# A transformer block on one core: the maximum of score tile 4 moved up on VectorE, one store moved back on ScalarE

### What is the reference?

```
h   = film(rmsnorm(x, norm1_w), cond, film1_w, film1_b)
Q, K, V = h @ q_w + q_b, h @ k_w + k_b, h @ v_w + v_b
attn = softmax(Q @ K.T * D ** -0.5)
x   = x + attn @ V @ proj_w + proj_b
h   = film(rmsnorm(x, norm2_w), cond, film2_w, film2_b)
out = x + gelu(h @ mlp_w1 + mlp_b1) @ mlp_w2 + mlp_b2
```

### Which lines change?

Two orders change, at tiles 3 and 4, and no instruction is added or taken away. On VectorE the row maximum and the bias of tile 4 come right behind those of tile 3, ahead of the turn of tile 3. On ScalarE the store of turned tile 3 comes behind the rounding of turned-back tile 1, and ahead of the exponential of tile 4.

```
                 if t >= LAG - 1:
                     crossed_hi(t - LAG + 1)
+                if t == LAG:
+                    store_turned(t - 1)
                 if 2 <= t < LAG:
                     store_turned(t - 1)
 ...
                 exp(t)
-                if t in (0, LAG - 1):
+                if t == 0:
                     store_turned(t)
...
                 if t == LAG - 1:
                     crossed_lo(0)
-                row_maximum(t)
+                if t != LAG:
+                    row_maximum(t)
+                if t == LAG - 1:
+                    row_maximum(LAG)
```

### What did one profiled run look like?

One profiled execution on the slowest core, in us unless ns is written; L12 is line 12 of the kernel. 1 busy time (PEld: TensorE's weight loads), 2 busy tenths in 40 slices (PEclk: granted clock), 3 DMA queues, 4 the chain that ended last, 5 costly groups with the idle time before them and its releaser, 6 DMA issues.

```text
span 225.7 us, 3509 instructions
## 1 busy us (share of the span) xinstructions
PE 219.8 (97%) x1284; PEld 191.9 (85%) x1284; DVE 149.0 (66%) x279; ACT 113.8 (50%) x217; POOL 73.1 (32%) x102
## 2 busy tenths in 40 slices
PE   6999999999999999999999999999999999999994
PEld 4888888888799999999999999888788878889994
DVE  1679667587999998899899962248524852445223
ACT  4386854254433366323477750584458445644440
POOL 1668752003356216554355235045004500200000
PEclk9999999999999999999999999999999999999999
DMA  6975001076566879664565560000600060002002
GB/s 188 343 262 190 0 18 30 3 247 219 187 204 217 263 241 259 199 206 151 184 205 182 190 205 7 0 0 31 227 24 0 28 219 35 0 0 94 3 0 93
DMA packets 17875, 29.08 MB, mean 129 GB/s; under 512 B 2113, under 2 KB 12097, under 8 KB 17730
## 3 DMA queue, kind: packets, MB, share of 16 engines
q1 hardware_dynamic: 15408, 20.47, 28.8%
q10 hardware_dynamic: 2450, 8.39, 10.1%
HBM read 16.79 MB, written 12.06 MB: 128 GB/s over the span
## 4 chain that ended last, share of the span: by engine, by line
PE 84%; DVE 8%; ACT 2%; issue 2%; POOL 2%; DMA 1%; ACTq 0%; POOLq 0%
PE psum L807 36%; PE psum L923 19%; PE psum L979 9%; PE psum L971 5%; PE psum L977 5%; PE psum L843 3%; DVE row_max L674 2%; PE psum L799 2%; ACT probs L443 2%; PE psum L837 1%; PE psum L875 1%; DVE x_rows L772 1%; DVE raw L694 1%; DVE probsT L699 1%; PE psum L866 1%
## 5 line engine op out<-in xcount | busy, mean ns | idle before, releaser
L753 DVE TENSOR_TENSOR G_all<-probs,G_all 128x512 fp32r<-128x512 f32 x32 | 22.4, 709 | 44.4 <-ACT G_all L519 44.4
L923 PEld LDWEIGHTS psum<-V_all,probsT 128*128 128x128 f32 x384 | 47.4, 188 | 2.1 <-DVE probsT L699 0.9
L807 PE MATMUL psum<-hT,w 128*128 128x512 f32 x192 | 49.1, 392 | 0.0
L923 PE MATMUL psum<-V_all,probsT 128*128 128x256 f32 x384 | 48.0, 281 | 0.4 <-DVE probsT L699 0.4
L807 PE MATMUL psum<-hT,G_all 128*128 128x512 f32 x192 | 46.5, 392 | 0.0
L519 ACT ACTIVATE probs<-psum,vcol 128x512 f32<-128x512 f32 x32 | 22.0, 689 | 45.0 <-PE psum L807 44.5
L807 PEld LDWEIGHTS psum<-hT,w 128*128 128x128 f32 x192 | 35.5, 188 | 6.8
L807 PEld LDWEIGHTS psum<-hT,G_all 128*128 128x128 f32 x192 | 35.0, 188 | 7.1 <-ACT probs L443 0.2
L454 ACT CAST probsT<-keys_first 128x1024 fp32r<-128x1024 f32 x16 | 16.8, 1048 | 31.8 <-DVE raw L694 15.1
L348 POOL TENSOR_TENSOR x_rows<-x_rows,add_row 128x256 f32<-128x256 f32 x16 | 11.8, 739 | 63.4 <-DVE probsT L699 63.4
L979 PE MATMUL psum<-w,G_all 128*128 128x512 f32 x84 | 30.5, 398 | 0.0
(11 more groups left out here) (92 smaller groups left out, 268.9 us busy)
## 6 DMA issues: line engine op xcount, KB each, us to landing
keys_first<-crossing SPq DMA_DIRECT2D x64, 128.0 KB, 3.0
crossing<-raw ACTq DMA_DIRECT2D x8, 512.0 KB, 3.7
crossing<-turned ACTq DMA_DIRECT2D x7, 512.0 KB, 3.7
out_dram<-x_rows SPq DMA_DIRECT2D x7, 256.0 KB, 3.1
x_rows<-in_x_dram SPq DMA_DIRECT2D x3, 512.0 KB, 7.8
rows_crossing<-raw SPq DMA_DIRECT2D x3, 512.0 KB, 2.6
raw<-rows_crossing SPq DMA_DIRECT2D x12, 128.0 KB, 2.8
raw<-in_mlp_w_dram SPq DMA_DIRECT2D x1, 1024.0 KB, 5.0
```

The costliest lines, as they stand in the source:

```text
L753: dve.tensor_tensor(gelu[:, m, LO, :], gelu_full[:, m % 2, :], gelu[:, m, HI, :].bitcast(F32), ALU.subtract).then_inc(gelu_ready, 1)
L807: last = pe.matmul(dst, stationary(a, k), moving(b, k), start=(n == len(tiles) * len(PASSES) - 1), stop=(n == 0))
L923: last = pe.matmul(bank(6 + t % 2, D), probsT[:, t % 2, a, k, :], V_all[:, t // KT * KT + k, s, :], start=(n == 0), stop=(n == KT * len(PA ...
```

### What were the times without the change?

| | before |
|---|---|
| median of 3 runs | 228.92 us |
| profiled execution, its own time | 227.52 us |
| its span in the profile | 225.7 us |
| TensorE matmul (PE) busy | 219.8 us, 97% of the span |
| VectorE (DVE) busy | 149.0 us, 66% |
| ScalarE (ACT) busy | 113.8 us, 50% |
| GpSimd (POOL) busy | 73.1 us, 32% |
| chain that ended last | PE 84%, DVE 8%, ACT 2%, issue 2%, POOL 2%, DMA 1% |

### Did it help?

Run time stayed within half a per cent, down by 0.29%.

Over 19 executions of each kernel the median fell from 228.92 us to 228.14 us. The ratio over all these executions (that of the two medians alone is 0.9966) is 0.9971, with a 95% interval of 0.9957 to 0.9984: a gain of 0.4 to 1.0 us, most likely 0.66.

What follows compares the result with a forecast made beforehand. The prediction took TensorE to bound the kernel, through its gap ahead of tile 1's attention product. Gap 0.43 us plus slow restart made 0.69 us, with the hand-over 0.84 us: 228.92 - 0.84 = 228.1 us, range 227.5 to 228.8.

Steps and rivals of the forecast that it cites:

- What bounds the kernel, and that the saving reaches the end: TensorE bounds; its last gap, 0.43 us ahead of tile 1's attention product, should come off the end in full.
- Both moves are needed: Ahead of tile 1's low half: tile 4's maximum on VectorE, turned tile 3's store on ScalarE; counted together, 0.84 us.
- The maximum fits into VectorE's idle time: VectorE before tile 3's turn: the 1.18 us maximum of tile 4 moves into 1.27 us idle; turn slips 0.2 us.
- Rounding first from 56.8 us, low half from 58.2 to 59.4 us: Tile 1: ScalarE rounds 56.8 to 57.8 us if keys have landed; VectorE's low half ends at 59.4, not 60.7.
- late keys: ScalarE's rounding of tile 1: if its keys land only at 58.4 us, the low half gains nothing.
- that bound of 58.41: Tile 1's keys for ScalarE's rounding: in the kernel before they had landed by 58.41 us at the latest.
- The way to slower: ScalarE's rounding blocks; turned tile 3's store goes out 1.4 us later, tile 3's attention waits: about 230.0 us.
- The sum: TensorE around tile 1's attention product: gap 0.43 us, plus slow restart, 0.69 us; with the scores' hand-over 0.84 us.
- slow restart: TensorE at tile 1's attention product after the gap: 3.10 us instead of 2.84, saved with the gap.
- hand-over: TensorE's scores ahead of tile 1's attention product: without a pause they take 2.78 us and not 2.93.
- The time: Whole kernel: 228.92 - 0.84 = 228.1 us, range 227.5 to 228.8.
- faster by over 0.3%: Whole kernel: likeliest class, chance 0.56, against 0.40 for within 0.3% and 0.04 for slower.

### Why was the prediction right, and where a term was off?

The main cause: the change closes TensorE's one wait in the attention stage, the one ahead of tile 1's attention product, by making the low half of tile 1 (the second part of its turned-back probabilities, which VectorE makes once ScalarE has rounded the first) start 0.96 us earlier against TensorE's scores of tile 5 (1.12 us behind their start instead of 2.08). TensorE, which is busy without a wait nearly to the end from there on, is 0.67 us earlier at the next tile and 0.66 us earlier at the last addition. With only VectorE's order changed the kernel stood at a ratio of 1.0012, with only ScalarE's at 0.9993, with both at 0.9971 (0.9957 to 0.9984).

**What bounds the kernel, and that the saving reaches the end.** Right. The prediction said that only TensorE's gap counts and that nothing later takes it up. With the low half put 0.77 us later in the kernel before, the last addition started 0.80 us later; with it put behind the turn of tile 4 in the changed kernel, TensorE waited 1.87 us and the time was 0.73% (0.45% to 1.01%) above that of the kernel before.

**Both moves are needed.** The prediction counted them together and did not price them one by one, but named both obstacles: the maximum in front of the low half on VectorE, the store in front of the rounding on ScalarE. In the kernel before, the two paths to the low half ended within 0.16 us of each other. With the maximum moved alone, VectorE waited 1.50 us for the rounding; with the store moved alone, the rounding was done and VectorE was busy with the maximum. The Trainium skill, in "PSUM — Partial Sum Buffer", section "Engine vs sequencer instructions", says that the queues of ScalarE and VectorE are strictly first in, first out. The trace agrees: with only the maximum moved, ScalarE stood idle 1.77 us ahead of the rounding, behind a store that waited for the turn of tile 3; with the store moved behind it, the rounding waited for its keys alone.

**The maximum fits into VectorE's idle time.** Right in kind. The forecast put the maximum of tile 4 into the 1.27 us in which VectorE waited for the exponential of tile 3. The turn of tile 3 slipped by 0.09 us and not by 0.2, as the turn starts 0.19 us behind the start of the bias, before that instruction's record ends.

**Rounding first from 56.8 us, low half from 58.2 to 59.4 us.** Off in time, without effect. The forecast let ScalarE round tile 1 as soon as it fell idle. The turned-back probabilities of tile 1 (its keys) had not landed by then: ScalarE waited 0.72 us for them, rounding began at 57.44 and the low half at 58.53 us on the time axis of the kernel before (1.82 us less than in the changed kernel's trace), held by the rounding and not by the turn. The prediction had named late keys as the case in which nothing is gained; they came 0.97 us earlier than that bound of 58.41. The forecast had TensorE ready some 0.8 us after the end of the low half; it was 62.01 - (60.35 + 1.23) = 0.43 us. Of that only 0.29 us can be lost free of cost, by the traces: behind a low half that holds TensorE up the next scores start some 4.21 us later, and without a wait they start 5.62 us behind the scores of tile 5, so the low half may start 5.62 - 4.21 = 1.41 us behind these and starts 1.12.

**The way to slower.** The forecast's strongest way to a slower kernel was that the store of turned tile 3 goes out 1.4 us later, behind a rounding that waits, and holds up tile 3's attention product. The rounding did wait, but the store went out 0.70 us behind the start of the scores of tile 5 instead of 0.62: ScalarE's queue issued it at 59.93 us, right after the turn, while the rounding ran until 60.32 us. The low half of tile 3 then started 0.68 us behind the scores ahead of its attention product, where it had been 0.28 us, and TensorE did not wait.

**The sum.** This is the step that was off. The forecast added 0.43 us of gap, 0.26 us for a slow restart of TensorE after the wait (3.10 us for an attention product instead of 2.84) and 0.15 us for the hand-over from the scores ahead of it (2.93 for 2.78): 0.84 us. Measured was 0.67. The gap and the hand-over were right: 60.77 - (57.41 + 2.78) = 0.58 us. The restart was mis-sized: from the start of the attention product to the start of the next scores it is 63.70 - 60.77 = 2.93 us after a wait (2.93 to 2.95 us in the four other traces with a wait there) and 64.85 - 62.01 = 2.84 us without one, so the restart cost 0.09 us. The 3.10 us run up to a modelled end, which reaches 0.17 us past the start of the next matmul, while the 2.84 us are a piece of the chain from end to end; the same row of the timeline reads 3.00 us without a wait. The Trainium skill, in "TensorE: Matmul & The Clock Gate", section "Part 2: What happens when you issue a matmul", says that TensorE can pull a weight load ahead of running matmuls. The trace agrees: the first weights of tile 1's attention load 0.23 us ahead of its first matmul in the changed kernel, and at the same 60.77 us as the matmul in the kernel before, where the wait held both. With the low half put 0.37 us later in the changed kernel, TensorE's matmuls did not wait at all, but the first weights again began with the first matmul (both at 62.28 us) and the product took 65.22 - 62.28 = 2.94 us, which points to the late weight load, and not to the idle time ahead of it, as what costs the 0.1 us.

**The time.** Forecast 228.1 us, measured 228.14 us. The medians differ by 0.78 us and the ratio gives 0.66 us, which is what the traces show; the agreement with 228.1 us to 0.04 us is better than the sum behind it, and so in part luck. By the ratio the gain is 0.29%, at the very edge of the forecast's likeliest class, faster by over 0.3%.

### What carries over to other kernels?

When an instruction that the bounding engine waits for itself needs two others, look at how far apart those two end: here they tied within 0.16 us, so that by the traces the move on VectorE alone lost 0.06 us, the move on ScalarE alone gained 0.18 us, and both together gained 0.66 us. Take the gain from start to start on the bounding engine, and not from the length of a chain piece or from the share of an engine on the chain: here a fall of VectorE's share from 8% to 2% stood for 0.3% of the time. Where a move brings an instruction forward that needs a transfer, ask when the transfer lands: here ScalarE waited 0.72 us for it and VectorE 0.45 us for ScalarE, and 0.29 us of slack was left.

### What did the runs show that was not expected?

The start of the kernel varies from one execution to the next by more than this change is worth. In the profiled execution of the changed kernel the first weights held up TensorE, and the chain begins with them (start us, us, what):

```profile
1.61 5.03 DMA raw<-in_qk_weights_dram
...
6.68 3.81 PE psum L880 x8
10.49 1.71 PE psum L804 x8
```

In the profiled execution of the kernel before, TensorE did not wait for these weights, and the attention stage began 1.82 us earlier. From start to start the same two pieces took 3.27 and 0.87 us there, and 3.60 and 1.71 us in the changed kernel. In five of the seven traces TensorE waited 0.40 to 0.72 us for these weights, and the scores of tile 5 began at 58.65 to 59.57 us; in the other two it did not wait, and they began at 57.41 and 57.42 us. The granted clock reads 1.00, the 2.4 GHz level, in both profiled executions, and these runs don't show why the same matmuls took longer behind the wait.
